# A macaron block on eight cores: centring the attention input by a mean matmul in place of centred weights, with the first group sums, fillers and high parts reordered

**Profiler page.** How to read it: one execution, slowest core, us unless ns; L and a number is a source line. 1 busy time by engine, 2 the same in 40 slices (tenths; PEclk the granted TensorE clock), 3 DMA queues, 4 the chain that set the end, 5 groups by cost and what they waited for, 6 DMA issues and landing times.

```text
span 72.0 us, 1673 instructions; the slowest of 8 cores (70.8 to 72.0 us)
## 1 busy us (share of the span) xinstructions
PE 62.9 (87%) x664; PEld 50.0 (69%) x664; DVE 47.5 (66%) x119; ACT 45.4 (63%) x92; POOL 18.6 (26%) x27
## 2 busy tenths in 40 slices
PE   1983497999999998978999999999999799999940
PEld 0320423988899897956879959868667699999930
DVE  4979759999989858288499643929005060888550
ACT  5161979479999923778989865766831417995000
POOL 5902406477443630305249200000000000000210
PEclk9999755589999999999999999999999999999999
DMA  1897998200000000000000000000000000000004
GB/s 7 271 132 246 322 344 263 99 0 9 0 0 0 0 14 0 0 0 5 0 0 0 0 0 9 0 0 0 0 0 0 9 0 0 0 0 9 0 1 145
DMA packets 2023, 3.39 MB, mean 47 GB/s; under 512 B 352, under 2 KB 608, under 8 KB 2016
## 3 DMA queue, kind: packets, MB, share of 16 engines
q1 hardware_dynamic: 2016, 3.29, 16.4%
HBM read 3.03 MB, written 0.26 MB: 46 GB/s over the span
## 4 chain that ended last, share of the span: by engine, by line
PE 61%; ACT 16%; DVE 14%; DMA 4%; issue 2%; DVEq 0%
PE ps L263 8%; PE ps L275 7%; PE ps L415 6%; PE ps L434 6%; PE ps L391 5%; PE ps L406 5%; DMA wfc<-w_fc 4%; ACT u L555 4%; ACT uh L557 3%; ACT r L553 3%; PE ps L340 3%; PE ps L465 3%; PE ps L370 3%; PE ps L480 2%; ACT prob L542 2%; DVE ul L740 2%
## 5 line engine op out<-in xcount | busy, mean ns | idle before, releaser
L891 POOL TENSOR_TENSOR w<-prob,w_signed 128x512 fp32r<-128x512 bf16 x8 | 9.3, 1161 | 11.9 <-DVE prob L722 11.9
L836 DVE TENSOR_REDUCE nmax<-ps 128x2 fp32r<-128x512 f32 x16 | 10.1, 683 | 2.4 <-PE ps L391 2.4
L622 ACT ACTIVATE prob<-ps 128x512 f32<-128x512 f32 x16 | 9.0, 598 | 2.9 <-PE ps L415 2.9
L896 POOL TENSOR_TENSOR gain<-ms,neg_half 128x2 f32<-128x2 f32 x2 | 1.4, 714 | 28.8 <-DVE on_diag L750 28.8
L275 PE MATMUL ps<-w,uh 128*128 128x256 f32 x32 | 8.4, 301 | 0.2 <-DVE ul L740 0.2
L263 PE MATMUL ps<-xh,w 128*128 128x256 f32 x32 | 8.4, 346 | 0.0
L218 PE MATMUL ps<-filler 128*128 128x512 bf16 x16 | 6.5, 536 | 1.4 <-DVE filler L764 1.4
L275 PE MATMUL ps<-w,ul 128*128 128x256 f32 x32 | 7.7, 278 | 0.0
L553 ACT ACTIVATE r<-ps 128x512 f32<-128x512 f32 x8 | 4.7, 592 | 3.6 <-PE ps L263 3.3
L263 PE MATMUL ps<-xl,w 128*128 128x256 f32 x32 | 6.8, 296 | 0.0
L740 DVE TENSOR_TENSOR ul<-u,uh 128x512 fp32r<-128x512 f32 x8 | 6.3, 786 | 0.7 <-ACT uh L557 0.3
(11 more groups left out here) (100 smaller groups left out, 129.0 us busy)
## 6 DMA issues: line engine op xcount, KB each, us to landing
wfc<-w_fc SPq DMA_DIRECT2D x4, 256.0 KB, 5.6
wproj<-w_proj SPq DMA_DIRECT2D x4, 256.0 KB, 7.2
wqkv<-w_qkv SPq DMA_DIRECT2D x1, 384.0 KB, 8.4
x<-hidden SPq DMA_DIRECT2D x1, 256.0 KB, 3.3
wo<-w_o SPq DMA_DIRECT2D x1, 256.0 KB, 7.4
y<-x SPq DMA_DIRECT2D x2, 128.0 KB, 1.8
rope_sb<-rope SPq DMA_DIRECT2D x1, 16.0 KB, 7.7
```

The lines of the kernel that those rows point to most:

```text
L622: e.activation(prob[:, :, w, :], halves(ps[:, ST_BANK[w % NST], :]), ACT.Exp, scale=HD ** -0.5).then_inc(a["exp_done"], 1)
L836: e.tensor_reduce(nmax[:, hp, t, :], halves(ps[:, MAX_BANK[m % NMAX], :]), AX.X, ALU.max, negate=True).then_inc(a["max_done"], 1)
L891: e.tensor_tensor(chunk_out(c), halves(w_mark[:, c, :]), halves(w_signed[:, c, :]), ALU.mult).then_inc(tern_done, 1)
```

**Timings so far.**

| | before |
|---|---|
| time, median of 3 | 73.94 us (73.87 to 80.33) |
| profiled execution: time / span of the slowest core | 73.89 us / 72.0 us |
| spans of the eight cores | 70.8 to 72.0 us |
| PE busy (TensorE) | 62.9 us, 87% |
| DVE busy (VectorE) | 47.5 us, 66% |
| ACT busy (ScalarE) | 45.4 us, 63% |
| POOL busy (GpSimd) | 18.6 us, 26% |

**Computes.**

```python
def _layernorm(x, axis=-1, eps=1e-05):
    m = jnp.mean(x, axis=axis, keepdims=True)
    v = jnp.var(x, axis=axis, keepdims=True)
    return (x - m) / jnp.sqrt(v + eps)
...
    x = x + 0.5 * _L0_ffn_ref(_layernorm(x, axis=-1), L0_ffn_W_fc, L0_ffn_W_proj)
    x = x + _L0_attn_ref(_layernorm(x, axis=-1), L0_attn_Wq, L0_attn_Wk, L0_attn_Wv, L0_attn_Wo)
    x = x + 0.5 * _L0_ffn_ref(_layernorm(x, axis=-1), L0_ffn_W_fc, L0_ffn_W_proj)
    return x
```

**Change tried.** The weights are used as they are. `wc`, its PSUM bank, the matmuls that centre the weights and ScalarE's copies of them are gone. TensorE turns x by matmuls with the identity that leave the PSUM group open, and adds to each tile a matmul of the broadcast mean with -I, which subtracts each token's mean from the turned x. VectorE makes -I at the start, and aggregates the moments of tile 0 before it takes the statistics of tile 1. Three fillers stand where the second centring of the weights was. At the start TensorE has 11 fillers instead of 5 behind the first group sum, the second group sum ahead of the turn, and other fillers between the next ones; ScalarE takes the inputs' high parts ahead of the magnitudes of chunk 3.

```diff
@@ TensorE @@
-            def centre_weights(half):
-
-                if half == 0:
-                    e.wait_ge(wqkv_in, 16)
-                    e.wait_ge(centring_made, 2)
-                    e.wait_ge(ffn_sem[0]["relu_done"], 2)
-                else:
-                    e.wait_ge(a["wc_done"], 1)
-                for k_out in range(KD):
-                    for k in range(KD):
-                        mm = e.matmul(ps[:, WC_BANK, RCOL * k_out:RCOL * k_out + RCOL], centring[:, int(k != k_out), :],
-                                      wqkv[:, k, RCOL * half:RCOL * half + RCOL], start=k_out == 0 and k == 0,
-                                      stop=k == KD - 1, skip_group_check=True)
-                mm.then_inc(a["wcp_done"], 1)
...
             group_sums(0)
-            keep_busy(5, H_BANK[3])
+            keep_busy(11, H_BANK[3])
+            group_sums(1)
             e.wait_ge(ident_made, 2)
             turn(0, TURN_BANK)
-            group_sums(1)
             group_sums(2)
+            keep_busy(2, H_BANK[3])
+            group_sums(3)
             keep_busy(1, H_BANK[3])
-            group_sums(3)
-            keep_busy(3, H_BANK[3])
             hidden_pair(0, 0)
...
             sum_squares(0, 1)
-            centre_weights(0)
             group_sums(7)
...
             project_pair(0, 3)
-            centre_weights(1)
-
-
+            keep_busy(3, H_BANK[3])
             for t in range(NT):
                 e.wait_ge(ffn_sem[0]["x_done"], t + 1)
                 for k in range(KD):
-                    mm = e.transpose(ps[:, XT_BANK[t], P * k:P * k + P], x[:, t, P * k:P * k + P], ident[:])
-                mm.then_inc(ln_sem[1]["turned"], 1)
+                    e.matmul(ps[:, XT_BANK[t], P * k:P * k + P], x[:, t, P * k:P * k + P], ident[:], start=k == 0,
+                             stop=False, skip_group_check=True)
+            e.wait_ge(neg_made, KD)
+            for t in range(NT):
+                e.wait_ge(ln_sem[1]["aggr_done"], t + 1)
+                e.matmul(halves(ps[:, XT_BANK[t], 0:D]), mv[:, t, 0:1].to_broadcast([P, P]), neg_ident[:],
+                         start=False, stop=True, skip_group_check=True).then_inc(ln_sem[1]["turned"], 1)
 
             def project(bank, col, width, done):
                 for t in range(NT):
                     e.wait_ge(a["xt_done"], t + 1)
-                    e.wait_ge(a["wc_done"], 1 + int(col >= RCOL))
+                    e.wait_ge(wqkv_in, 16)
                     for k in range(KD):
                         mm = e.matmul(ps[:, bank[t], width * t:width * t + width], xt[:, k, P * t:P * t + P],
-                                      wc[:, k, col:col + width], start=k == 0, stop=k == KD - 1, skip_group_check=True)
+                                      wqkv[:, k, col:col + width], start=k == 0, stop=k == KD - 1, skip_group_check=True)
@@ ScalarE @@
             magnitudes(2)
+            inputs_high(0)
             magnitudes(3)
-            inputs_high(0)
...
-            centred_weights(0)
...
-            centred_weights(1)
@@ VectorE @@
-            e.tensor_scalar(centring[:, 0, :], ident[:], -1.0 / D, None, ALU.add).then_inc(centring_made, 1)
+            for k in range(KD):
+                e.tensor_scalar(neg_ident[:, k, :], ident[:], -1.0, None, ALU.mult).then_inc(neg_made, 1)
...
                 stats(1, t)
-            moments(1)
+                e.wait_ge(ln_sem[1]["bn_done"], t + 1)
+                e.bn_aggr(mv[:, t, :], bn[:, t, :]).then_inc(ln_sem[1]["aggr_done"], 1)
             variances(1)
```

More of the change, by code:

```diff
@@ L62 @@
 TURN_BANK, H_BANK, Y_BANK, SSQ_BANK = (2, 3), (4, 5, 6, 7), (2, 4), (3, 0)
-WC_BANK = 5
 XT_BANK, KP_BANK, QP_BANK, RP_BANK = (0, 1), (2, 4), (6, 7), (5, 5)
@@ L87, in macaron_kernel @@
         filler = sb("filler", [P, 512], BF16)
-        centring = sb("centring", [P, 2, P])
+        neg_ident = sb("neg_ident", [P, KD, P])
         ident_r = sb("ident_r", [P, NT, P], F32R)
@@ L98, in macaron_kernel @@
         wo = sb("wo", [P, 2, D])
-        wc = sb("wc", [P, KD, WCOLS])
         rope_sb = sb("rope_sb", [P, NT, 2, ROT])
@@ L146, in macaron_kernel @@
         wqkv_in, wo_in, rope_in = sem("wqkv_in"), sem("wo_in"), sem("rope_in")
-        ident_made, group_ones_made, centring_made, va_ones = (sem("ident_made"), sem("group_ones_made"),
-                                                                sem("centring_made"), sem("va_ones"))
+        ident_made, group_ones_made, neg_made, va_ones = (sem("ident_made"), sem("group_ones_made"),
+                                                                sem("neg_made"), sem("va_ones"))
         k_zeros = sem("k_zeros")
@@ L158, in macaron_kernel @@
         ffn_sem = [{n: sem(f"f{i}_{n}") for n in FFN_SEMS} for i in range(2)]
-        ATT_SEMS = ("wcp_done wc_done xt_done kp_done qp_done rp_done xc_done ks_done qs_done rs_done va_done "
+        ATT_SEMS = ("xt_done kp_done qp_done rp_done xc_done ks_done qs_done rs_done va_done "
                     "kmul_done krot_done khi_done klo_done qmul_done qrot_done qhi_done qlo_done rmul_done rrot_done "
@@ L769, in _ @@
             e.memset(neg_half[:], -0.5).then_inc(dve_const, 1)
-            e.memset(centring[:, 1, :], -1.0 / D).then_inc(centring_made, 1)
             e.wait_ge(ident_made, 2)
```

**Effect.** The kernel now needs 0.51% less time.

| | before | after |
|---|---|---|
| time, median of 22 runs each | 73.91 us | 73.50 us |
| ratio after / before, 95% interval | | 0.9949 (0.9924 to 0.9974) |
| profiled execution: span of the slowest core | 72.0 us (core 1) | 71.6 us (core 6) |
| spans of the eight cores | 70.8 to 72.0 us | 70.7 to 71.6 us |
| granted clock, mean of each core | 0.953 to 1.000 | 0.994 to 1.000 |

The ratio makes 0.38 us of 73.91 us, with an interval of 0.19 to 0.56 us. The two slowest cores of the profiled executions differ by as much.

The account below looks back on a forecast made before the run. ScalarE and VectorE were taken to set the pace from 14.9 to 23.8 us, and the projections' weight loads at the entry. -1.1 - 0.2 + 0.45, about -0.85 us, gave 73.1 us, range 72.1 to 74.1.

Parts of the forecast that it names:

- the two opposed parts: Weight preparation up to 15 us gains 1.1 and 0.2 us; the entry into the attention costs 0.45 us.
- the mean's step: Entry to the attention: each turned half waits for its mean and a matmul of 256 columns, estimated about 0.45 us.
- The start: Weight preparation, second sum ahead of the turn: ScalarE could come 1.8 us earlier, VectorE 1.1; the later counts, -1.1 us.
- The first centring of the weights: Ahead of the last group sum: dropping its 1.30 us of TensorE removes VectorE's 0.26 us wait, -0.2 us.
- The entry: Into the attention: second copy starts about 29.0 instead of 28.4 us, projections bound by 24 weight loads end +0.45 us.
- The second centring: Ahead of x's turn, ending 27.87 us: transposes waited for it hardly longer than for x; removal gains under 0.1 us.
- The clock, the way to the slower side: TensorE idles between 19 and 26 us, clock falls to 0.50, path takes 2 us more: 75.1 us; slower by over 2%, 0.06.

**Why the prediction was wrong.**

It forecast 73.1 us, 0.85 us less; the ratio makes it 0.38 us. The direction and the two opposed parts were right. The sum was more than twice the measured gain, since the mean's step at the entry to the attention was priced at less than half of what it costs and a gain was counted that isn't there.

**Main cause of the measured outcome.** The new order of the start gives about 0.9 us, and the mean's step between the turn of x and its copy costs as much (0.94 us), of which the removal of the second centring of the weights, with a slower turn and three fillers in its place, gives 0.35 us back. The start's order alone brought the kernel to a ratio of 0.984, and VectorE's update of x 0.93 us earlier on the mean of the cores. The new centring alone made the kernel slower, ratio 1.006, and the way from the update to the first attention maxima 8.94 to 9.53 us long, 0.59 us more. With both, the maxima come 0.30 us earlier and the time falls by 0.38 us. With the mean's matmul left out of the changed kernel this way was 8.59 us, and the ratio 0.982: 0.94 us less than with it, and 0.35 us less than before.

The cores are of two kinds, by what the update of x waits for: on four cores before, the slowest among them, it is GpSimd's `gain`, on the other four TensorE's last projections. So it is after, where the slowest core is again one of the first kind.

**The start, forecast 1.1 us earlier: right in size, on the slowest core by another limit.** Between the slowest cores of the two profiles the update of x moved from 26.56 to 25.46 us, 1.10 us; the mean of eight cores moved by 0.89 us. The second group sum ahead of the turn cut VectorE's wait from 1.17 to 0.22 us, and the high parts filled ScalarE's wait for a transfer. It was forecast that VectorE would be the later one, behind ScalarE by 0.7 us. On the slowest core after it is ScalarE, which runs without a gap from the landing of chunk 1 at 8.05 us; this transfer had come at 7.01 us on the slowest core before, so that the two distances match as closely as they do is partly luck. On four of the other cores of after the chain to x does run through VectorE, and on through GpSimd's last ternary weights.

**The first centring of the weights, forecast 0.2 us: nothing.** With the new start and this centring kept, VectorE took 8.85 to 8.87 us from the scales of chunk 2 to those of chunk 7 on each core, exactly as with it removed. The centring alone changed gave x 0.04 us. Before, six of eight cores had 8.86 or 8.87 us too. The 0.26 us wait read from the trace belongs to the slowest core (9.29 us), on which TensorE had run at a granted clock of 0.50 until 14.6 us; one more core had 9.04 us. The new start alone already takes the wait away, so its gain was counted twice.

**The entry, forecast 0.45 us longer: this is the step that failed most.** It measured 0.74 us between the slowest cores (8.72 to 9.46 us) and 0.59 us on the mean. The forecast moved the second copy by 0.6 us and let the projections wait for it. But the first copy sets them: their first 16 passes took 2.07 us before and 2.08 us after, without a stop in between. And both copies moved further: the first from 1.57 to 2.28 us behind x's update, 0.71 us, the second by 0.9 us. The term that was mis-sized is the mean's step, priced at 0.45 us: left out, it gave 0.94 us on the mean of the cores and 1.00 us on cores of the first kind. It has two parts that were too small. The mean's matmul of the first tile stands, in TensorE's order, behind the turn of the second tile, and the turn runs as eight passes where it had four: it lasted from 26.00 to 27.04 us, so this matmul began 0.15 us after the mean was there. And from its start to the copy went 0.70 us, where 0.45 us for a matmul of 256 columns had been taken from the pace of a row of matmuls. That pace is the time until TensorE can start the next one and not the time until its result can be read.

The moments and the turn are side by side. With the wait for the moments taken away alone, the copy came 0.11 us earlier on cores of the first kind and no earlier on those of the second; with the turn halved to four passes alone, no earlier on the first and 0.09 us on the second. What is serial behind both is the mean's matmul itself, and the order that puts tile 1's turn ahead of it. No run here put the first tile's mean ahead of the second tile's turn. On the cores of the second kind the three fillers in place of the second centring stand in the way too: the turn begins 0.92 us behind the update there, right behind them, and 0.54 us on the first kind. No run here took these fillers out.

The Trainium skill (PSUM — Partial Sum Buffer, PSUM: the matmul accumulator) says that the first matmul of a group clears the written marks of the whole bank, and a later one adds only where the mark is set. By that rule the two halves of a tile in one bank can't both open a group, and the change is written so (only k = 0 opens one); the run with transposes gave each half a bank of its own, and no run here added the mean onto two groups opened in one bank.

**The second centring, forecast under 0.1 us: it was worth about 0.3 to 0.4 us.** The forecast argued that the turn had waited for it hardly longer than for x. But the turn starts with the first tile, which is ready sooner. On the slowest core before, the turn began 1.15 us behind the start of x's update, as soon as TensorE was through with this centring, and the chain that ended last goes through it; on the slowest core after it began at 0.54 us. Without the centring and without the mean's matmul, the maxima came 8.45 us behind the update on cores of the first kind, 8.73 us before, and 8.73 us on the second, 9.15 us before. That kernel still has the turn in eight passes and the three fillers, so these 0.28 and 0.42 us are what the removal gave net of them. The entry's 0.59 us are 0.94 us for the mean's step less 0.35 us for this, and the forecast had both too small.

With the new start alone all eight cores are of the second kind, and the distance to the maxima is 9.14 us, since x then comes while TensorE still has the rest of the last pair and the second centring ahead of the turn. Against that kernel the new entry costs 0.39 us on the mean and 0.46 us on cores of that kind, not 0.74 us. The second centring held the turn on every core, and by 0.42 us more on the second kind.

**The clock, the way to the slower side: it didn't come.** With 2.8 us of matmuls gone, TensorE was busy for 6.67 of 8.10 us from 14.6 to 22.7 us, and the granted clock stayed 1.00 there. The Trainium skill (TensorE: Matmul & The Clock Gate, Why this matters for your kernels) advises to keep TensorE's idle gaps short, since one long gap brings the clock down. The traces agree in part: before, it fell to 0.50 on six of eight cores, behind 1.3 to 2.3 us without a matmul, and in after, with at most 0.8 us without one up to 10 us, on none. Two cores before kept 1.00 even behind 2.27 us without one. And where it fell again, with five fillers instead of eleven, the update of x came no later.

**What to carry to other kernels.**

A gain in front of a stage moves all engines against each other there, so price the stage behind it at the new arrival, not at the old one, and look for what the first instruction of that stage waited for there: work put in to fill a gap, fillers too, can be the thing waited for. Moving a correction from weights, which are ready early, to data that has just arrived puts it on the serial path; count its full time from issue to the reader's start, and where it stands in the engine's order. And before a wait is counted as a gain, look at it on more than one core.

**What the runs showed of the hardware that wasn't expected.**

- The granted clock fell to 0.50 for about 6 us in the weight preparation of the slowest core before, to 0.976 or less on the mean of six of eight cores, and in after on none (0.994 at least). With five fillers it fell on three cores (mean 0.976). The first ReLU started 3.12, 3.13 and 3.46 us behind chunk 3's magnitudes there, 3.12 to 3.23 us on the cores of after: one core of the three lost a third of a microsecond, half of it in a wait for a transfer, the other two nothing. Before, where the order was the old one, this distance was 3.65 to 5.29 us.
- The granted clock of a trace can miss a slow stretch. On the late core of the kernel with only the start reordered it stands at 1.00 throughout, but the eleven fillers ran at one in 0.43 us until 9.6 us (4.64 us in all, 2.57 to 3.50 us on the cores of after), where the three fillers ahead of x's turn take 0.21 us each. A group sum of 512 columns took 0.61 us there at 4.92 us and 0.38 us at 9.80 us.
- With the new order the landing of a transfer often picks the slowest core. Chunk 1's magnitudes began between 6.67 and 8.05 us on the cores of after, and the core with 8.05 us was the slowest. So it was with five fillers (7.75 us, span 71.4 us) and with transposes (8.12 us, 71.7 us), where the latest core was again the slowest of the eight. It wasn't without the mean's matmul, nor with only the start reordered, where the slowest core was held up by its fillers, nor before, where the core with the latest landing (7.85 us) had 71.6 us of 72.0 us.
- Turning a block of 128x128 float32 by a matmul with the identity takes two passes, by a transpose one: four blocks took 1.05 us in eight passes against 0.60 us in four, the last pass's 0.27 us included in both. The Trainium skill (TensorE: Matmul & The Clock Gate, Terms) gives the transpose mode as four times faster for FP32; in these rows it is at most two times, one pass in place of two.
